# Eight-core attention and feed-forward block: another order for the opening loads, projections and splits

## The chip, the cores and the metric

One Trainium2 chip, eight cores, one program on all of them. Each core takes half of the query rows of one of four sequences. The metric is the device time in microseconds of the slowest core, for one launch. Engines: PE is TensorE, DVE is VectorE, ACT is ScalarE, POOL is GpSimd, SP is SyncE, which only issues DMAs here.

## What is computed

The reference, cut to what matters (x is 4 x 1024 x 128 in float32, 16 heads of 64):

```python
x = x + layernorm(attention(layernorm(x), wq, wk, wv, wo))
x = x + layernorm(ffn(layernorm(x), w_gate, w_up, w_down))
# attention: q, k, v = x @ w.T per head; causal softmax(q @ k.T / 8) @ v; concat @ wo.T
# ffn: (silu(x @ wg.T) * (x @ wu.T)) @ wd.T, weights int32 / 127, hidden 384
```

## The kernel before

Every float32 factor is split into a float16 high part and a float16 low part (names in _hi and _lo), and a product is made of three float16 matmuls. ScalarE writes the high part of a projection from PSUM. The low part is PSUM times scale minus the high part, and VectorE makes it. For three projections named in STAGED, ScalarE also copies the PSUM bank to a float32 buffer in SBUF (out_sb, zn and x1 are borrowed for that), and GpSimd makes the low part from there; this frees VectorE and the bank.

The work on a core is a list of items, START, then a loop over heads, then END. All engines walk it; VectorE has a list of its own for the opening, START_DVE. The items are:

- ("s", h, c): head h's scores for the row maxima, bank c of five, two banks in turn (s_ps). VectorE reduces each to part_max (L981). After c=4 it joins two parts (L986) and scales the result (L991): neg_max(h).
- ("misc", "m", h, 0): TensorE turns neg_max to a row, ScalarE copies it beside the queries (L821). All ("st", h, j) of the head need it.
- ("st", h, j): the transposed scores of slot j. ScalarE takes the exponential (p_f, L835) and its high part (p_hi, L844); GpSimd makes the low part p_lo (L1182), for some slots VectorE (L1004). ("pv", h, i) multiplies by the values. ScalarE may not write p_f of the next head before p_lo of this one is made.
- ("misc", "k"|"q", u, half): projections of the keys (two halves) and queries of pair u, that is heads 2u and 2u+1. SyncE copies them by DMA from k_hi, k_lo, q_hi and q_lo to the stacked buffers ks_all and qs_all. For pair 0 there is no DMA: the projections kd and qd write there directly, with doubled weights.
- ("misc", "v", g, i): values of four heads for two key tiles (v_ext).
- GpSimd prepares the weights of each pair: scale, high, low (L1171, L1173, L1175), in POOL_ORDER. Those of pair 0 come first by small loads on ScalarE's queue.

FIRST_BANKS says in which PSUM bank each of the first projections lies; a projection waits until the previous one in its bank has been read. GpSimd's own order after pair 0's weights is written out at the end of its block: weights of wv for pair 1, then xv (x of the first tile with some key columns weighted), the ones column, the other two weights of pair 1, the identity in float16, the three staged low parts, wk of pair 2, and then p_lo as the items ask for it.

SyncE first issues all loads: x in two halves, the identity, the constant spare rows of stacked buffer 0, the weights of pairs 1 to 7 of wk, wq and wv, the key masks, spare 1, w_o, spare 2, the feed-forward weights and the residual rows xo; then the stacking of each pair when its projections are there.

## Time and profile before

| what | us |
|---|---|
| median of the runs of this kernel (183.65 and 184.37) | 184.01 |
| the profiled execution | 183.06 |
| its slowest core, core 1 (span) | 181.3 |
| spans of the eight cores | 178.3 to 181.3 |

The profile is of one execution. A span is from the first to the last instruction of a core. Busy shares of core 1 over its span: PE 83%, DVE 86%, ACT 71%, POOL 61%. Shares over the whole span mix stages, so the sections below look at stretches. Times within a trace count from the start of the core's own span.

### The profile page before, as it was taken

Reading aid. Unit: us, or ns where it says so; the run is one execution under the profiler, and the core shown is the slowest. Engines: PE = TensorE matmul, PEld = TensorE weight load, DVE = VectorE, ACT = ScalarE, POOL = GpSimd, SP = SyncE. Lnnn points to the kernel's source line nnn. Section 1 sums busy time; section 2 is a strip of 40 time slices with the busy share of each in tenths; the row PEclk is TensorE's granted clock in tenths of the full one; section 3 lists DMA queues with packets and bytes.
Section 4 is the critical chain, followed back from the end, with each engine's and each line's share of the span. In section 5 each row is a group of like instructions: output and inputs, shape, how many; then the busy total and the mean of one; then the engine's idle time right before and its main releaser. Section 6 shows DMA issues by size and latency. Waiting matters only on the chain.

```text
span 181.3 us, 4815 instructions; the slowest of 8 cores (178.3 to 181.3 us)
## 1 busy us (share of the span) xinstructions
PE 150.2 (83%) x1706; PEld 106.5 (59%) x1706; DVE 155.2 (86%) x371; ACT 128.1 (71%) x263; POOL 111.0 (61%) x162
## 2 busy tenths in 40 slices
PE   7269968698899989979988998899898694899740
PEld 2033525367667866857677676758686584763530
DVE  1594889899999998999999899989998979567683
ACT  4024769687979979896997799698978863243812
POOL 1263829687958876993797699466668626033331
PEclk9965999999999999999999999999999999699975
DMA  4999997538305800930363066009300000000001
GB/s 125 174 300 219 210 211 174 119 79 199 77 4 130 191 1 7 232 87 4 87 160 75 0 162 150 17 21 223 81 4 0 0 4 0 4 2 2 4 0 58
DMA packets 13177, 16.28 MB, mean 90 GB/s; under 512 B 1632, under 2 KB 9184, under 8 KB 13152
## 3 DMA queue, kind: packets, MB, share of 16 engines
q1 hardware_dynamic: 12720, 15.77, 37.0%
q8 instruction: 14, 0.23, 0.7%
q10 hardware_dynamic: 432, 0.20, 0.6%
q14 instruction: 11, 0.09, 0.3%
HBM read 5.60 MB, written 0.26 MB: 32 GB/s over the span
## 4 chain that ended last, share of the span: by engine, by line
DVE 44%; PE 35%; issue 7%; DMA 6%; ACT 3%; POOL 3%; SPq 0%; DVEq 0%; ACTq 0%
DVE part_max L981 15%; PE o_ps L690 4%; DMA x_sb<-xk 4%; PE st_ps L652 4%; DVE v_ext L963 3%; PE s_ps L629 3%; DVE o_n L1026 3%; PE st_ps L654 3%; DVE part_max L986 3%; DMA ks_all<-k_lo 2%; PE o_ps L696 2%; DVE k_lo L963 2%; DVE neg_max L991 2%; POOL rstd L1143 2%; PE misc_ps L577 2%
## 5 line engine op out<-in xcount | busy, mean ns | idle before, releaser
L1182 POOL TENSOR_TENSOR p_lo<-p_f,p_hi 128x448 f16<-128x448 f32 (+1 forms) x69 | 74.2, 1085 | 31.3 <-ACT p_hi L844 25.3
L981 DVE TENSOR_REDUCE part_max<-s_ps 128x1 f32<-128x512 f32 (+1 forms) x80 | 53.1, 680 | 1.8 <-PE s_ps L629 1.0
L835 ACT ACTIVATE p_f<-st_ps 128x448 f32<-128x448 f32 (+1 forms) x80 | 44.8, 563 | 13.4 <-PE st_ps L655 12.6
L844 ACT CAST p_hi<-p_f 128x448 f16<-128x448 f32 (+1 forms) x76 | 44.3, 582 | 0.0
L652 PE MATMUL st_ps<-qs_all,ks_all 128*128 128x512 f16 (+7 forms) x128 | 32.9, 286 | 0.0
L690 PE MATMUL o_ps<-v_ext,p_hi 128*128 128x129 f16 x270 | 29.5, 220 | 0.0
L654 PE MATMUL st_ps<-qs_all,ks_all 65*128 65x448 f16 (+6 forms) x112 | 29.1, 274 | 0.0
L696 PE MATMUL o_ps<-v_ext,p_lo 128*128 128x65 f16 x300 | 29.0, 193 | 0.0
L690 PEld LDWEIGHTS o_ps<-v_ext,p_hi 128*128 128x128 f16 x270 | 23.0, 97 | 3.4
L629 PE MATMUL s_ps<-ks_all,qs_all 128*128 128x512 f16 (+1 forms) x64 | 20.5, 325 | 4.6 <-DMA ks_all<-k_lo 2.2
L655 PE MATMUL st_ps<-qs_all,ks_all 128*128 128x64 f16 x128 | 23.4, 193 | 0.0
L696 PEld LDWEIGHTS o_ps<-v_ext,p_lo 128*128 128x128 f16 x300 | 23.3, 97 | 0.0
L1143 POOL TENSOR_TENSOR rstd<-veps,minus_half 128x2 f32<-128x2 f32 (+1 forms) x8 | 6.4, 794 | 17.1 <-DVE veps L928 17.1
L655 PEld LDWEIGHTS st_ps<-qs_all,ks_all 128*128 128x128 f16 x128 | 12.6, 98 | 5.2
L631 PE MATMUL s_ps<-ks_all,qs_all 128*128 128x128 f16 x128 | 14.8, 218 | 0.3 <-DVE part_max L981 0.3
L652 PEld LDWEIGHTS st_ps<-qs_all,ks_all 128*128 128x128 f16 x128 | 11.9, 97 | 2.3 <-ACT qs_all L821 0.5
L654 PEld LDWEIGHTS st_ps<-qs_all,ks_all 65*128 65x128 f16 x112 | 10.9, 97 | 0.9
L631 PEld LDWEIGHTS s_ps<-ks_all,qs_all 128*128 128x128 f16 x128 | 10.0, 97 | 2.3 <-DVE part_max L981 0.6
L629 PEld LDWEIGHTS s_ps<-ks_all,qs_all 128*128 128x128 f16 x64 | 6.1, 97 | 8.7 <-issue 3.7
L577 PE MATMUL misc_ps<-ident,neg_max 128*1 128x128 f16 x56 | 5.4, 218 | 6.3 <-DVE neg_max L991 3.3
L991 DVE TENSOR_SCALAR neg_max<-part_max 128x4 f16<-128x4 f32 x16 | 10.0, 624 | 0.6
L1175 POOL TENSOR_TENSOR w_lo<-w_raw,w_hi 128x128 f16<-128x128 f32 x21 | 9.0, 430 | 1.8
(234 smaller groups left out, 369.0 us busy)
## 6 DMA issues: line engine op xcount, KB each, us to landing
ks_all<-k_hi SPq DMA_DIRECT2D x14, 256.0 KB, 3.7
qs_all<-q_hi SPq DMA_DIRECT2D x14, 192.0 KB, 3.7
ks_all<-k_lo SPq DMA_DIRECT2D x14, 128.0 KB, 3.0
qs_all<-aux_q SPq DMA_DIRECT2D x3, 384.0 KB, 10.3
qs_all<-q_hi SPq DMA_DIRECT2D x14, 64.0 KB, 3.6
qs_all<-q_lo SPq DMA_DIRECT2D x14, 64.0 KB, 2.1
ks_all<-aux_k SPq DMA_DIRECT2D x3, 256.0 KB, 11.7
x_sb<-xk SPq DMA_DIRECT2D x2, 256.0 KB, 5.3
```

The source lines that it names most:

```text
L629: last = mm(o[:, 0:full * P], q[:, 0, rows], k[:, 0, t0 * P:(t0 + full) * P], start=True, stop=True)
L631: last = mm(o[:, (t - t0) * P:(t - t0 + 1) * P], q[:, 1 + t % 2, rows], k[:, 1, t * P:(t + 1) * P], start=True, stop=True)
L652: mm(o, k[:, 0, key], q[:, 0, q0:ROWS], start=True, stop=False)
L654: mm(o[:, GROUP:], k[0:HEAD + 1, 1, key], q[0:HEAD + 1, 3, q1:ROWS], start=False, stop=False)
L655: last = mm(o[:, 0:GROUP], k[:, 1, key], q[:, 3, q0:q1], start=False, stop=True)
L690: mm(o, chunk(p_hi, t), value(t)[:, 0:WIDE], start=start, stop=False)
L696: return mm(o[:, HEAD:] if i else o, chunk(p_lo, t), value(t)[:, HEAD:WIDE], start=False, stop=stop)
L835: nc.scalar.activation(p_f[:, j, 0:SLOT_WIDTH[j]], st_ps[:, (h * NS + j) % 2, 0:SLOT_WIDTH[j]], ACT.Exp).then_inc(exp_done, 1)
L844: nc.scalar.copy(slot_part(p_hi, h, j), p_f[:, j, 0:SLOT_WIDTH[j]]).then_inc(hi_done["act"], 1)
L981: nc.vector.tensor_reduce(part_max[:, h % 2, cols], s_ps[:, n % 2, 0:len(parts) * keys].rearrange("p (i k) -> p i k", k=keys), AX_X, ALU.m ...
L991: ts(neg_max[:, h % 2, :], part_max[:, h % 2, 2:6], 1.0 / MAX_UNIT, None, ALU.mult).then_inc(neg_max_made, 1)
L1182: gp.tensor_tensor(slot_part(p_lo, h, j), p_f[:, j, 0:SLOT_WIDTH[j]], slot_part(p_hi, h, j), ALU.subtract).then_inc(lo_done["pool"], 1)
```

## The change

Three things. First, the weights of pair 1 (64 KB each of wk, wq, wv) are loaded by DMAs of their own on ScalarE's queue, after its warm-up activation, with semaphores w_second_in, and GpSimd splits them one by one in the order wk, wq, wv before xv. The large loads hold pairs 2 to 7 only, come after spare 1, and are waited for before wk of pair 2. Second, in START the keys and queries of pair 1 are projected between the score banks of head 0, and the value projections v(0,0) and v(0,1) move between head 1's; STAGED becomes k(1,1), q(1,0), v(0,0), so that q_lo(1,0) is made by GpSimd and v_lo(0,1) by VectorE, and the bank table follows. Third, SyncE issues w_o, spare 2, the feed-forward weights and xo (second_loads) only after it has stacked pair 1.

TensorE, from s(0,2) on, before (s_ps is a score bank; the six st_ps rows are v(0,1), the last is k(1,0)) and after:

```order
L629 MATMUL s_ps<-ks_all,qs_all 128x256
L631 MATMUL s_ps<-ks_all,qs_all 128x128 x2
L542 MATMUL st_ps<-w_hi,xT_hi 128x256
L543 MATMUL st_ps<-w_lo,xT_hi 128x256
L544 MATMUL st_ps<-w_hi,xT_lo 128x256
L542 MATMUL st_ps<-w_hi,xT_hi 128x256
L543 MATMUL st_ps<-w_lo,xT_hi 128x256
L544 MATMUL st_ps<-w_hi,xT_lo 128x256
L631 MATMUL s_ps<-ks_all,qs_all 128x128 x4
L629 MATMUL s_ps<-ks_all,qs_all 128x256
L631 MATMUL s_ps<-ks_all,qs_all 128x128 x2
L542 MATMUL o_ps<-xT_hi,w_hi 128x512
```

```order
L640 MATMUL s_ps<-ks_all,qs_all 128x256
L642 MATMUL s_ps<-ks_all,qs_all 128x128 x2
L553 MATMUL o_ps<-xT_hi,w_hi 128x512
L554 MATMUL o_ps<-xT_lo,w_hi 128x512
L555 MATMUL o_ps<-xT_hi,w_lo 128x512
L642 MATMUL s_ps<-ks_all,qs_all 128x128 x4
L553 MATMUL st_ps<-xT_hi,w_hi 128x512
L554 MATMUL st_ps<-xT_lo,w_hi 128x512
L555 MATMUL st_ps<-xT_hi,w_lo 128x512
L640 MATMUL s_ps<-ks_all,qs_all 128x256
L642 MATMUL s_ps<-ks_all,qs_all 128x128 x2
L553 MATMUL st_ps<-xT_hi,w_hi 128x512
```

k(1,0) (o_ps) and k(1,1) (st_ps) now stand before s(0,3) and s(0,4), where v(0,1) stood before s(0,3) and nothing before s(0,4); the last row after is q(1,0).

GpSimd, the last rows before the first p_lo. Before (the first three rows are wq of pair 1) and after:

```order
L1171 TENSOR_SCALAR w_raw<-w_raw 128x128
L1173 CAST w_hi<-w_raw 128x128
L1175 TENSOR_TENSOR w_lo<-w_raw,w_hi 128x128
L1203 CAST ident<-ident 128x128
L1189 TENSOR_TENSOR v_ext<-out_sb,v_ext 128x8x64
L1189 TENSOR_TENSOR v_ext<-zn,v_ext 128x8x64
L1189 TENSOR_TENSOR k_lo<-x,k_hi 128x512
L1171 TENSOR_SCALAR w_raw<-w_raw 128x128
L1173 CAST w_hi<-w_raw 128x128
L1175 TENSOR_TENSOR w_lo<-w_raw,w_hi 128x128
L1182 TENSOR_TENSOR p_lo<-p_f,p_hi 128x512
```

```order
L1210 TENSOR_TENSOR xv_hi<-xT_hi,key_cols_sb 128x128
L1211 TENSOR_TENSOR xv_lo<-xT_lo,key_cols_sb 128x128
L1212 CAST v_ext<-key_ones_sb 128x64
L1214 CAST ident<-ident 128x128
L1202 TENSOR_TENSOR k_lo<-out_sb,k_hi 128x512
L1202 TENSOR_TENSOR q_lo<-zn,q_hi 128x512
L1202 TENSOR_TENSOR v_ext<-x,v_ext 128x8x64
L1184 TENSOR_SCALAR w_raw<-w_raw 128x128
L1186 CAST w_hi<-w_raw 128x128
L1188 TENSOR_TENSOR w_lo<-w_raw,w_hi 128x128
L1195 TENSOR_TENSOR p_lo<-p_f,p_hi 128x512
```

The weights of pair 1 moved ahead of xv. The staged low parts were v(0,0), v(0,1), k(1,1) and are k(1,1), q(1,0), v(0,0); both lists end with wk of pair 2 and p_lo(0,0).

VectorE, head 1's reductions after k_lo(1,0), before and after:

```order
L963 SCALAR_TENSOR_TENSOR k_lo<-o_ps,k_hi 128x512
L981 TENSOR_REDUCE part_max<-s_ps 128x1 x2
L981 TENSOR_REDUCE part_max<-s_ps 128x2
L981 TENSOR_REDUCE part_max<-s_ps 128x1
L986 TENSOR_TENSOR part_max<-part_max 128x2
L991 TENSOR_SCALAR neg_max<-part_max 128x4
L963 SCALAR_TENSOR_TENSOR q_lo<-misc_ps,q_hi 128x512
L963 SCALAR_TENSOR_TENSOR v_ext<-y_ps,v_ext 128x8x64
L963 SCALAR_TENSOR_TENSOR v_ext<-misc_ps,v_ext 128x8x64
```

```order
L976 SCALAR_TENSOR_TENSOR k_lo<-o_ps,k_hi 128x512
L994 TENSOR_REDUCE part_max<-s_ps 128x1 x2
L994 TENSOR_REDUCE part_max<-s_ps 128x2
L976 SCALAR_TENSOR_TENSOR v_ext<-misc_ps,v_ext 128x8x64
L994 TENSOR_REDUCE part_max<-s_ps 128x1
L999 TENSOR_TENSOR part_max<-part_max 128x2
L1004 TENSOR_SCALAR neg_max<-part_max 128x4
L976 SCALAR_TENSOR_TENSOR v_ext<-y_ps,v_ext 128x8x64
L976 SCALAR_TENSOR_TENSOR v_ext<-misc_ps,v_ext 128x8x64
```

One operation changed its place and kind: q_lo(1,0) stood behind the scaled maxima of head 1, v_lo(0,1) stands before the last reduction of that head. The length of the list is the same.

The diff:

```diff
--- before.py
+++ after.py
@@ -108,7 +108,7 @@
     for n, w in ((7, 1), (10, 0), (6 if u % 2 else 13, 2)):
         POOL_WEIGHTS[divmod(2 * (u - 3) * NS + n, NS)] = (w, u)
 POOL_WEIGHTS = dict(sorted(POOL_WEIGHTS.items()))
-POOL_ORDER = [(2, 1), (1, 1), (0, 1), (1, 2)] + list(POOL_WEIGHTS.values())
+POOL_ORDER = [(1, 1), (0, 1), (2, 1), (1, 2)] + list(POOL_WEIGHTS.values())
 
 
 OUTPUT_WEIGHTS = {("st", 2, 2): 0, ("st", 6, 2): 1, ("st", 9, 2): 2, ("st", 12, 2): 3}
@@ -135,20 +135,22 @@
 
 START = (
     misc_items(("x", 0, 0), ("x", 1, 0), ("kd", 0, 0), ("kd", 0, 1), ("qd", 0, 0), ("kd", 1, 0), ("kd", 1, 1))
-    + [("s", 0, 0), ("s", 0, 1)] + misc_items(("v", 0, 0), ("qd", 1, 0)) + [("s", 0, 2)] + misc_items(("v", 0, 1))
-    + [("s", 0, 3), ("s", 0, 4)] + misc_items(("k", 1, 0), ("m", 0, 0), ("k", 1, 1)) + [("st", 0, 0), ("s", 1, 0)]
-    + [("st", 0, 1), ("s", 1, 1)] + misc_items(("q", 1, 0)) + [("st", 0, 2), ("s", 1, 2)]
-    + [("st", 0, 3), ("s", 1, 3), ("st", 0, 4), ("s", 1, 4)] + misc_items(("v", 0, 2), ("m", 1, 0), ("v", 0, 3))
+    + [("s", 0, 0), ("s", 0, 1)] + misc_items(("qd", 1, 0)) + [("s", 0, 2)] + misc_items(("k", 1, 0))
+    + [("s", 0, 3)] + misc_items(("k", 1, 1)) + [("s", 0, 4)] + misc_items(("q", 1, 0), ("m", 0, 0))
+    + [("st", 0, 0), ("s", 1, 0), ("st", 0, 1), ("s", 1, 1)] + misc_items(("v", 0, 0)) + [("st", 0, 2), ("s", 1, 2)]
+    + misc_items(("v", 0, 1)) + [("st", 0, 3), ("s", 1, 3), ("st", 0, 4), ("s", 1, 4)]
+    + misc_items(("v", 0, 2), ("m", 1, 0), ("v", 0, 3))
 )
 
 START_DVE = (
     misc_items(("x", 0, 0), ("x", 1, 0), ("kd", 0, 0), ("kd", 0, 1), ("qd", 0, 0)) + [("s", 0, c) for c in range(NM)]
     + misc_items(("kd", 1, 0), ("kd", 1, 1), ("qd", 1, 0)) + [("s", 1, 0)] + misc_items(("k", 1, 0))
-    + [("s", 1, 1), ("s", 1, 2), ("s", 1, 3), ("s", 1, 4)] + misc_items(("q", 1, 0), ("v", 0, 2), ("v", 0, 3))
-    + misc_items(("v", 0, 0), ("v", 0, 1), ("k", 1, 1), ("m", 0, 0), ("m", 1, 0)) + [("st", 0, j) for j in range(NS)]
+    + [("s", 1, 1), ("s", 1, 2), ("s", 1, 3)] + misc_items(("v", 0, 1)) + [("s", 1, 4)]
+    + misc_items(("v", 0, 2), ("v", 0, 3))
+    + misc_items(("v", 0, 0), ("q", 1, 0), ("k", 1, 1), ("m", 0, 0), ("m", 1, 0)) + [("st", 0, j) for j in range(NS)]
 )
 
-STAGED = [("v", 0, 0), ("v", 0, 1), ("k", 1, 1)]
+STAGED = [("k", 1, 1), ("q", 1, 0), ("v", 0, 0)]
 assert sorted(START) == sorted(START_DVE)
 
 
@@ -207,7 +209,7 @@
 
 
 
-FIRST_BANKS = [0, 1, 2, 3, 4, 5, 0, 2, 1, 3, 4, 2, 3, 0, 5, 4, 1]
+FIRST_BANKS = [0, 1, 2, 3, 4, 5, 0, 1, 4, 2, 3, 2, 0, 1, 5, 4, 0]
 BANK = FIRST_BANKS + [n % 2 for n in range(len(FIRST_BANKS), len(MISC) - 1)] + [2]
 
 
@@ -337,6 +339,7 @@
 
         x_in = [sem("x_in0"), sem("x_in1")]
         w_first_in = [sem(f"w_first_in{w}") for w in range(3)]
+        w_second_in = [sem(f"w_second_in{w}") for w in range(3)]
         w_in = [sem(f"w_in{w}") for w in range(4)]
         xo_in, f_in, const_in, key_in = (sem(n) for n in ("xo_in", "f_in", "const_in", "key_in"))
         spare_in = [sem(f"spare_in{b}") for b in range(K_BUFS)]
@@ -471,17 +474,20 @@
                              ).then_inc(spare_in[b], 16)
 
             spare(0)
-            for w in FIRST_WEIGHTS:
-                sp.dma_start(w_raw[:, w, 1:, :].rearrange("p u c -> p (u c)"), (wq, wk, wv)[w][:, P:]).then_inc(w_in[w], 16)
             sp.dma_start(key_cols_sb[:, :], key_cols).then_inc(key_in, 16)
             sp.dma_start(key_ones_sb[:, :], key_ones).then_inc(key_in, 16)
             spare(1)
-            sp.dma_start(w_raw[:, 3, :, :].rearrange("p u c -> p (u c)"), wo).then_inc(w_in[3], 16)
-            spare(2)
-            for f, src in enumerate((wg, wu, wd)):
-                sp.dma_start(f_int[:, f, :], src).then_inc(f_in, 16)
-            sp.dma_start(xo_sb[:, :, :], xo.rearrange("(i p) d -> p i d", p=P)).then_inc(xo_in, 16)
-
+            for w in FIRST_WEIGHTS:
+                sp.dma_start(w_raw[:, w, 2:, :].rearrange("p u c -> p (u c)"), (wq, wk, wv)[w][:, 2 * P:]
+                             ).then_inc(w_in[w], 16)
+
+            def second_loads():
+
+                sp.dma_start(w_raw[:, 3, :, :].rearrange("p u c -> p (u c)"), wo).then_inc(w_in[3], 16)
+                spare(2)
+                for f, src in enumerate((wg, wu, wd)):
+                    sp.dma_start(f_int[:, f, :], src).then_inc(f_in, 16)
+                sp.dma_start(xo_sb[:, :, :], xo.rearrange("(i p) d -> p i d", p=P)).then_inc(xo_in, 16)
 
             for u in range(1, PAIRS):
                 b = u % K_BUFS
@@ -511,15 +517,20 @@
                 queries_high(0)
                 if u == 1:
                     sp.wait_ge(misc_lo, lo_count(misc_at("k", u, 0)))
-                    sp.wait_ge(staged_lo, len(STAGED))
+                    sp.wait_ge(staged_lo, STAGED.index(("k", 1, 1)) + 1)
                 else:
                     sp.wait_ge(misc_lo, lo_count(misc_at("k", u, 1)))
                 keys_low(0)
                 queries_high(1)
                 keys_low(1)
-                sp.wait_ge(misc_lo, lo_count(misc_at("q", u, 0)))
+                if u == 1:
+                    sp.wait_ge(staged_lo, STAGED.index(("q", 1, 0)) + 1)
+                else:
+                    sp.wait_ge(misc_lo, lo_count(misc_at("q", u, 0)))
                 for h in range(2):
                     sp.dma_start(qs[b][h][0:HEAD, 3, :], q_lo[rows(h), u % 2, :]).then_inc(q_lo_stacked[b][h], 16)
+                if u == 1:
+                    second_loads()
 
             for m in range(2):
                 sp.wait_ge(out_ready, m + 1)
@@ -793,6 +804,8 @@
 
             act.wait_ge(const_made, 1)
             nc.scalar.activation(warm[:, :], minus_half[:, :], ACT.Exp)
+            for w in FIRST_WEIGHTS:
+                act.dma_start(w_raw[:, w, 1, :], (wq, wk, wv)[w][:, P:2 * P]).then_inc(w_second_in[w], 16)
 
             for n, w in enumerate(FIRST_WEIGHTS):
                 act.wait_ge(w_scaled, n + 1)
@@ -1189,21 +1202,20 @@
                 gp.tensor_tensor(lo, stage(*task), hi, ALU.subtract).then_inc(staged_lo, 1)
 
             for w in FIRST_WEIGHTS:
-                pool.wait_ge(w_in[w], 16)
-            weights(2, 1)
+                pool.wait_ge(w_second_in[w], 16)
+                weights(w, 1)
 
             pool.wait_ge(key_in, 32)
             pool.wait_ge(misc_lo, lo_count(misc_at("x", 0, 0)))
             gp.tensor_tensor(xv_hi[:, :], xT_hi[:, 0, :], key_cols_sb[:, :], ALU.mult).then_inc(xv_made, 1)
             gp.tensor_tensor(xv_lo[:, :], xT_lo[:, 0, :], key_cols_sb[:, :], ALU.mult).then_inc(xv_made, 1)
             gp.tensor_copy(v_ext[:, :, :, 2 * HEAD].rearrange("p b t -> p (b t)"), key_ones_sb[:, :]).then_inc(ones_made, 1)
-            weights(1, 1)
-            weights(0, 1)
             pool.wait_ge(const_in, 16)
             gp.tensor_copy(ident16[:, :], ident[:, :]).then_inc(ident16_made, 1)
-            staged_low("v", 0, 0)
-            staged_low("v", 0, 1)
-            staged_low("k", 1, 1)
+            for task in STAGED:
+                staged_low(*task)
+            for w in FIRST_WEIGHTS:
+                pool.wait_ge(w_in[w], 16)
             weights(1, 2)
             pending = None
             for item in ITEMS:
```

## Rows read from the trace of the kernel before

**Rows 1.** The page's first line, of core 1.

```profile
span 181.3 us, 4815 instructions; the slowest of 8 cores (178.3 to 181.3 us)
```

**Rows 2.** Core 1: stretch, length, busy time (instructions), clock, DMA share, GB/s.

```profile
18.00:26.00 8.00, 6.37 (x44) 3.23 (x43) 7.05 (x13) 5.34 (x11) 5.28 (x12) 1.00 1.05 221
...
60.00:100.00 40.00, 36.67 (x493) 28.86 (x491) 39.24 (x82) 35.09 (x73) 30.36 (x46) 1.00 0.38 89
```

**Rows 3.** Core 1, VectorE in time: start, us, line, output<-input, idle before.

```profile
8.12 0.87 DVE L918 BATCH_NORM_STATS2 bst<-x_sb 128x6 f32<-128x128 f32 x4 [2.08 <-DMA x_sb<-xk]
...
19.93 0.47 DVE L968 COPY qs_all<-qs_all 64x1024 f16<-64x1024 f16 x1
...
22.26 1.29 DVE L981 TENSOR_REDUCE part_max<-s_ps 128x2 f32<-128x512 f32 x2 [0.19 <-PE s_ps L631]
23.58 0.75 DVE L986 TENSOR_TENSOR part_max<-part_max 128x2 f32<-128x2 f32 x1
...
27.71 0.70 DVE L968 COPY qs_all<-qs_all 64x1024 f16<-64x1024 f16 x1
...
31.87 0.16 DVE L986 TENSOR_TENSOR part_max<-part_max 128x2 f32<-128x2 f32 x1
32.06 0.19 DVE L991 TENSOR_SCALAR neg_max<-part_max 128x4 f16<-128x4 f32 x1
32.17 0.68 DVE L963 SCALAR_TENSOR_TENSOR q_lo<-misc_ps,q_hi 128x512 f16<-128x512 f32 x1
...
34.21 0.69 DVE L963 SCALAR_TENSOR_TENSOR v_ext<-misc_ps,v_ext 128x512 f16<-128x512 f32 x1 [0.77 <-ACT v_ext L826]
...
35.42 1.29 DVE L981 TENSOR_REDUCE part_max<-s_ps 128x1 f32<-128x512 f32 x2
36.92 0.69 DVE L963 SCALAR_TENSOR_TENSOR k_lo<-misc_ps,k_hi 128x512 f16<-128x512 f32 x1 [0.20 <-ACT k_hi L826]
...
47.51 1.09 DVE L991 TENSOR_SCALAR neg_max<-part_max 128x4 f16<-128x4 f32 x1
...
49.77 1.27 DVE L981 TENSOR_REDUCE part_max<-s_ps 128x1 f32<-128x512 f32 x2
```

**Rows 4.** Core 0, VectorE: the reduction of s(0,2).

```profile
21.50 0.69 DVE L981 TENSOR_REDUCE part_max<-s_ps 128x1 f32<-128x512 f32 x1 [1.55 <-PE s_ps L631]
```

**Rows 5.** Core 0, GpSimd: the first weight split of pair 1.

```profile
17.26 0.30 POOL L1171 TENSOR_SCALAR w_raw<-w_raw 128x128 f32<-128x128 f32 x1 [6.65 <-DMA w_raw<-wv]
```

**Rows 6.** Core 1, GpSimd: one staged v_lo and two places with p_lo.

```profile
23.20 1.12 POOL L1189 TENSOR_TENSOR v_ext<-zn,v_ext 128x512 f16<-128x512 f32 x1 [0.72 <-ACT zn L828]
...
29.46 2.15 POOL L1182 TENSOR_TENSOR p_lo<-p_f,p_hi 128x512 f16<-128x512 f32 x2
...
47.42 2.15 POOL L1182 TENSOR_TENSOR p_lo<-p_f,p_hi 128x512 f16<-128x512 f32 x2
```

**Rows 7.** Core 1, SyncE's queue: the first key loads of pair 2.

```profile
38.48 1.27 SPq L495 DMA_DIRECT2D ks_all<-k_hi  x2
```

**Rows 8.** Core 1, ScalarE: the copy of wv's first pair.

```profile
11.04 0.30 ACT L799 CAST w_hi<-w_raw 128x128 f16<-128x128 f32 x1 [5.52 <-POOL w_raw L1149]
```

**Rows 9.** Core 1, TensorE: end of s(0,4), first two matmuls of k(1,0).

```profile
22.25 0.28 PE L631 MATMUL s_ps<-ks_all,qs_all 128*128 128x128 f16 x2
22.36 0.38 PE L542 MATMUL o_ps<-xT_hi,w_hi 128*128 128x512 f16 x1
22.57 0.38 PE L543 MATMUL o_ps<-xT_lo,w_hi 128*128 128x512 f16 x1
```

**Rows 10.** Core 1, groups of VectorE: count, busy us, mean ns, idle before.

```profile
L991 DVE TENSOR_SCALAR neg_max<-part_max 128x4 f16<-128x4 f32 x16 | 10.0, 624 | 0.6
...
L986 DVE TENSOR_TENSOR part_max<-part_max 128x2 f32<-128x2 f32 x16 | 8.6, 535 | 0.5
```

**Rows 11.** Core 1, DMA issues of the first 3 us: KB, us to landing.

```profile
w_raw<-wv ACTq DMA_DIRECT2D x1, 64.0 KB, 6.8
```

**Rows 12.** Core 7: 27 to 29 us, columns as in rows 2.

```profile
27.00:29.00 2.00, 2.00 (x7) 0.91 (x7) 1.58 (x4) 1.33 (x4) 1.85 (x3) 0.50 0.62 131
```

## The prediction

> **What bounds the kernel now.** I read the cores first, then the busy time by stretch, then the opening instruction by instruction. The profiled execution took 183.06 us; the slowest core, core 1, spans 181.3 [rows 1], so 1.76 us lie around the span. The kernel's median is 184.01, 0.95 above the profiled execution. The fastest core spans 178.3 [rows 1]: eight cores with the same program differ by 3 us.
>
> Between 60 and 100 us VectorE is busy 39.24 of 40 us [rows 2]. In the heads after the opening VectorE is therefore the bound, and nothing there is touched: a gain or loss must be made before core 1 starts the row maxima of head 2, s(2,0), at 35.42 [rows 3], and whatever VectorE wins or loses by then is carried to the end.
>
> What paces the opening differs by core. On core 1 the second half of x lands late: its statistics start at 8.12 [rows 3]. By the time it needs pair 1's weights they are there. On core 0 x is earlier, but VectorE idles 1.55 us before s(0,2) (21.50) [rows 4], because TensorE has the value projection v(0,0) in front of it, and GpSimd had waited 6.65 us for the large weight loads before it could split wv for pair 1 at 17.26 [rows 5]. The same 1.55 us stand on cores 2 and 7, 0.99 on core 3; cores 1, 4, 5, 6 show 0 to 0.39. So two groups of cores arrive at head 2 at about the same time for different reasons.
>
> A second thing is to be seen in the small operations of VectorE. Join and scaling of the maxima (L986, L991) take 0.16 and 0.19 at 31.87 and 32.06, but the join of head 0 takes 0.75 (23.58 to 24.33) [rows 3]: GpSimd's v_lo began at 23.20 and ran 1.12, to 24.32 [rows 6]. At 47.51 the scaling takes 1.09, to 48.60 [rows 3], with a GpSimd p_lo started at 47.42, the first of two in 2.15 [rows 6]. The small operation ends when GpSimd's instruction ends. The Trainium skill ("SBUF — State Buffer", Who interferes with whom) says that the two engines share a port pair, taken exclusively for a whole instruction by whichever issues first; both rows agree with it.
>
> **The change, part by part**, for core 1.
>
> (a) Pair 1's weights by separate 64 KB loads on ScalarE's queue, split by GpSimd first. Core 1 did not wait for them before s(0,2): 0. On cores 0, 2, 7 it removes up to 1.55 us. ScalarE issues three loads more ahead of its first copies, at most 1.9 us if each takes half of the 1.27 of SyncE's two [rows 7]. The copy of wv's first pair ran at 11.04 after 5.52 idle [rows 8], and nothing before it is on the way to x: the idle time is the cover, so 0. If that cover were gone it would cost up to 1.9.
>
> (b) Head 0's banks. k(1,0) takes the place of v(0,1) before s(0,3), same length. But k(1,1) now stands before s(0,4). Three matmuls of 512 columns, 0.21 apart [rows 9], are 0.64. s(0,4) was complete at 22.25+0.28=22.53 [rows 9], and VectorE came to it at 22.26+0.61=22.87 [rows 3], a slack of 0.34. So +0.30.
>
> (c) Join of head 0. GpSimd's v_lo no longer runs there: 0.75 becomes 0.16, -0.59. Against it stands the first staged task, now k_lo(1,1). Counted from the end of k(1,1)'s matmuls, ScalarE's two copies put GpSimd's start at about +1.20, and the reduction and join put VectorE's scaling at +1.16. That is a tie. I take the win; lost, the scaling waits 1.0 instead of 0.17 and the term is +0.2 to +0.4.
>
> (d) The head-1 copies. The first runs 0.70 with GpSimd at work and 0.47 in head 0 [rows 3]; GpSimd is idle there after the change: -0.2.
>
> (e) q_lo(1,0) leaves VectorE for GpSimd, v_lo(0,1) comes to it: the count is the same, but the place is not. q_lo stood behind neg_max(1) (32.17, next one 0.60 later), where VectorE afterwards idles 0.77 for v(0,3), which TensorE can only make behind m(1,0), which needs neg_max(1) [rows 3]. v_lo(0,1) stands before neg_max(1), so 0.60 moves from covered time onto the path: +0.6. Bounds: 0 if VectorE had to wait for s(1,4) anyway, +0.6.
>
> (f) GpSimd's backlog. v_lo(0,0) is now projected behind st(0,1), so GpSimd does it, the split of wk for pair 2, and then p_lo(0,0) and p_lo(0,1) about 1.6 to 2.5 us later than the 29.46 of before [rows 6]. These two p_lo then lie where VectorE joins and scales head 1, instead of three short weight operations. Floor: 0.16+0.19=0.35 as now, +0. Ceiling: both held in turn for the length of two p_lo, 2.15 [rows 6], +1.8. I take the mean over the 16 heads, 0.535+0.624=1.16 [rows 10], less 0.35: +0.8, since those heads have p_lo there as this one will.
>
> (g) Pair 1's keys and queries are stacked earlier. Before, s(2,0) is complete just before VectorE gets to it at 35.42: the transfer is covered by VectorE's own work and its going is worth nothing, except for 0.20 idle before k_lo(2,0) at 36.92, whose projection stood behind it [rows 3]: -0.2.
>
> (h) Late loads behind pair 1's stacking. w_o, the third spare, the three feed-forward weights and xo are 1984 KB; at the 221 GB/s of 18 to 26 us [rows 2] some 9 us of transfer. SyncE gets to them near 33, they end near 42. Pair 2's keys are issued from 38.48 [rows 7] and queue behind them; head 4's first maxima are reduced at 49.77 [rows 3]. That leaves some 3 us after a stacking of 4: 0.
>
> Sum for core 1: +0.30 -0.59 -0.2 +0.6 +0.8 -0.2 = +0.71, so 183.06+0.71=183.77. For a core like 0 it is 0.71-1.55=-0.8. Since the slowest core counts, and in the profiled run that is the one with the late x, the forecast is **183.8 us**, 0.2 below the median of before: no change.
>
> **Rivals.** (1) The weights' wait paces most executions. The profiled one is 0.95 faster than the median; if the others are slow by a late weight load and x is not late on any core, then the slowest core is one like 0 or 3 and gains 0.8 to 1.5, and cores whose TensorE clock fell after the wait gain more: core 7 had 0.50 of full speed, that is 1.2 GHz, from 27 to 29 us [rows 12]. 183.06+0.71-1.55: **182.2**. For it: five of eight cores show the wait or the fallen clock. Against: core 1.
>
> (2) Slower: the shared port at head 1. GpSimd's p_lo(0,0) and p_lo(0,1) run back to back; the join waits for the first, the scaling for the whole second. Then (f) is +1.8, and with the tie of (c) lost (+0.3 for -0.59) the sum is 0.30+0.3-0.2+0.6+1.8-0.2=+2.6: **185.7**. It decides when join of head 1 starts later than the start of p_lo(0,0). For it: 47.51 shows exactly this. Against: a core ahead of GpSimd's backlog meets the short weight operations. The skill's rule named above (whoever issues first holds the pair throughout) would by itself choose this case for any core whose join falls in that pair.
>
> (3) The loads collide. Six loads of 64 KB on ScalarE's queue share the engines with x: the last of the three now, wv, takes 6.8 us to land [rows 11], about as long as x's second half. If the three more hold x back by their own 192 KB at 221 GB/s, that is 0.9; or pair 2's keys come after 49.77. 183.8+0.9 to +2: **185**. The skill ("DMA: Bandwidth & Descriptors", Queues, rings and completion order) says that an engine takes turns between the rings of the two issuers, which speaks for this. Against: ScalarE's ring is already busy for as long as x is underway, so the added loads stand behind wv.
>
> (4) Nothing reaches the end, since each core's wait is replaced by an equal one: **184.0**.
>
> **How the numbers follow.** Forecast 0.45 (its own range 182.9 to 184.7), rival 1 0.27, rival 2 0.12, rival 3 0.06, rival 4 0.10. The range takes in rival 1 and most of rival 2: 181.7 to 185.7. A measurement can tell about 2% here, 3.7 us, that is below 180.3 or above 187.7. Rival 1 passes it only if every core gains over 3 us: 0.05. Slower needs rivals 2 and 3 together: 0.03. Same: 0.92.
>
> **What the changed profile would show.** No wait of GpSimd for wv near 17, and no 1.55 idle before s(0,2) on any core (a). VectorE's join of head 0 at 0.16 and a scaling of either 0.17 or about 1 (c). L986 and L991 of head 1 above 0.35 together, with p_lo(0,0) beside them (f). VectorE idle for over 1 us before v_lo(0,3) (e). SyncE's first keys of pair 1 near 24 instead of 26.4, no wait for k_lo before s(2,0), and none for keys before head 4 (g, h). s(2,0) on the slowest core at about 36, and about 34.7 on a core whose x is early. I would be wrong if the span follows something other than s(2,0), for instance if TensorE's clock in the last 30 us fell on other cores than now, which moves a core's end by over a microsecond, or if a head after the second shows VectorE waiting for TensorE.

## The result and the profile after

The changed kernel takes 186.81 us (median of 11 runs, 184.82 to 189.08) against 183.56 for the kernel before, measured beside it (10 runs, 182.88 to 185.99). The ratio is 1.016, 95% interval 1.011 to 1.021: slower, with an interval that reaches just past the 2% that the forecast named, and above the end of its range, 185.7. Ratios here and below leave out slow executions (over 1.5% above the fastest of their kernel, or with one half of the chip slowed), while the medians are of all, and the profiled one, at 187.86, counts as slow. The plain quotient of the two medians is 1.018.

First the page's first line, which answers to rows 1, then four cores of the list of cores.

```profile
span 186.1 us, 4818 instructions; the slowest of 8 cores (178.7 to 186.1 us)
```

```profile
core 0: 178.7 us, clock 0.967
...
core 3: 186.1 us, clock 0.927
core 4: 184.2 us, clock 0.945
...
core 7: 182.6 us, clock 0.947
```

The cores are spread over 7.4 us instead of 3. The fastest is where the fastest was (178.3); three are late, and those three show the lowest clocks. So look for something that strikes some cores only.

VectorE of core 3 in time (start, length, line, output and input, idle time before), answering to rows 3:

```profile
20.24 0.69 DVE L994 TENSOR_REDUCE part_max<-s_ps 128x1 f32<-128x512 f32 x1 [0.68 <-PE s_ps L640]
...
23.03 0.69 DVE L994 TENSOR_REDUCE part_max<-s_ps 128x2 f32<-128x512 f32 x1 [0.18 <-PE s_ps L642]
...
24.62 0.16 DVE L999 TENSOR_TENSOR part_max<-part_max 128x2 f32<-128x2 f32 x1
...
32.71 0.71 DVE L999 TENSOR_TENSOR part_max<-part_max 128x2 f32<-128x2 f32 x1
33.46 0.97 DVE L1004 TENSOR_SCALAR neg_max<-part_max 128x4 f16<-128x4 f32 x1
...
36.38 0.69 DVE L976 SCALAR_TENSOR_TENSOR v_ext<-misc_ps,v_ext 128x512 f16<-128x512 f32 x1 [1.37 <-ACT v_ext L839]
...
37.52 1.28 DVE L994 TENSOR_REDUCE part_max<-s_ps 128x1 f32<-128x512 f32 x2
...
52.27 1.38 DVE L994 TENSOR_REDUCE part_max<-s_ps 128x1 f32<-128x512 f32 x2
...
55.54 0.69 DVE L994 TENSOR_REDUCE part_max<-s_ps 128x1 f32<-128x512 f32 x1 [1.14 <-PE s_ps L642]
...
61.74 0.68 DVE L994 TENSOR_REDUCE part_max<-s_ps 128x1 f32<-128x512 f32 x1
```

From head 0's first reduction to head 2's it takes 37.52-20.24=17.28 us, where core 1 before took 16.10. From there to head 5's (61.74) it takes 24.22, where the cores before took 20.9 to 21.1. With a first reduction 0.92 later (20.24 against 19.32) and 0.38 less behind head 5 this is the 4.8 between the two slowest spans: 0.92+1.18+3.08-0.38. The largest term lies in a stretch that the prediction had called untouched.

The reason is on TensorE of core 3, and on SyncE's queue (late loads from 33.81, pair 2's keys from 41.20, which answers to rows 7):

```profile
34.57 0.38 PE L588 MATMUL o_ps<-ident,neg_max 128*1 128x128 f16 x4 [2.60 <-DVE neg_max L1004]
```

```profile
51.59 0.38 PE L640 MATMUL s_ps<-ks_all,qs_all 128*128 128x512 f16 x1 [2.24 <-DMA ks_all<-k_lo]
```

```profile
33.81 0.57 SPq L486 DMA_DIRECT2D w_raw<-wo  x1
...
37.47 0.44 SPq L490 DMA_DIRECT2D xo_sb<-xo  x1
41.20 1.29 SPq L501 DMA_DIRECT2D ks_all<-k_hi  x2
```

Time from issue to landing, first of pair 2's high keys on core 3, then of the same on core 1 before, then of head 4's low keys on core 3, for which TensorE waited, then of xo on core 3:

```profile
ks_all<-k_hi SPq DMA_DIRECT2D x2, 256.0 KB, 7.8
```

```profile
ks_all<-k_hi SPq DMA_DIRECT2D x2, 256.0 KB, 3.5
```

```profile
ks_all<-k_lo SPq DMA_DIRECT2D x1, 128.0 KB, 7.1
```

```profile
xo_sb<-xo SPq DMA_DIRECT2D x1, 256.0 KB, 10.5
```

xo is issued at 37.47 and lands near 48; the high keys are issued at 41.20 into that, take 7.8 instead of 3.5, and land near 49.0. TensorE came to s(4,0) at 51.59-2.24=49.35, 2.9 ahead of VectorE's 52.27, and stood there for head 4's low keys: issued at 44.43, they land at 51.5, after 7.1 us where the same transfer on core 1 before took 4.2. Whether it is the order in the queue or the shared rate that holds the keys back, no run separates. The Trainium skill ("DMA: Bandwidth & Descriptors", Queues, rings and completion order) says that each DMA engine takes the descriptors of a ring in the order of the ring; the keys, which land behind xo here and take 7.8 for 3.5, agree.

The windows show the second half of the price (stretch, length, busy time of the five engines, granted clock, DMA share, GB/s; core 3):

```profile
46.00:50.00 4.00, 3.34 (x42) 2.65 (x39) 3.91 (x11) 3.64 (x9) 3.09 (x6) 1.00 1.08 216
50.00:52.00 2.00, 0.41 (x6) 0.32 (x7) 1.99 (x3) 0.85 (x2) 2.00 (x2) 1.00 0.62 150
52.00:56.00 4.00, 4.00 (x48) 3.40 (x46) 2.73 (x5) 2.47 (x5) 0.06 (x1) 0.65 0.01 2
...
60.00:100.00 40.00, 37.53 (x494) 28.87 (x492) 39.23 (x84) 35.51 (x75) 31.64 (x46) 1.00 0.45 105
```

Behind the wait the granted clock is 0.65 over four microseconds, most of them at the lower level of 1.2 GHz, TensorE is busy all of them, and VectorE, busy 39.2 of 40 us from 60 on as in rows 2, waits for it. The same pair stands on core 4 (wait 2.86) and core 7 (2.85). Cores 0, 2 and 5 don't wait, and cores 1 and 6 wait 1.64 and 1.82 with no fall. The Trainium skill ("TensorE: Matmul & The Clock Gate", HAM oscillation) describes a wait for a DMA that drops the clock for the work behind it; cores 3, 4 and 7 agree, with waits of 2.24 to 2.86 us, shorter than the 3 to 5 us of its example.

### The profile page after: what moved, and what is told of

Read it like the earlier page. It is cut to its first block, busy times and chain, and to the rows that moved or that the text cites. A ratio compares the mean times of both kernels' runs of the same rounds, so it can differ in the third digit from the quotient of the medians.

```text
span 186.1 us, 4818 instructions; the slowest of 8 cores (178.7 to 186.1 us)
## 1 busy us (share of the span) xinstructions
PE 153.5 (82%) x1706; PEld 109.1 (59%) x1706; DVE 156.2 (84%) x371; ACT 128.0 (69%) x263; POOL 110.4 (59%) x162
## 4 chain that ended last, share of the span: by engine, by line
DVE 39%; PE 36%; DMA 8%; ACT 7%; issue 6%; POOL 2%; SPq 0%; DVEq 0%; ACTq 0%
DVE part_max L994 12%; PE o_ps L701 5%; PE st_ps L663 4%; DMA x_sb<-xk 4%; DMA ks_all<-k_lo 4%; DVE part_max L999 3%; PE st_ps L665 3%; DVE v_ext L976 3%; PE s_ps L640 3%; PE o_ps L707 2%; DVE k_lo L976 2%; DVE o_n L1039 2%; DVE neg_max L1004 2%; PE misc_ps L553 2%; POOL rstd L1156 2%
## 5 line engine op out<-in xcount | busy, mean ns | idle before, releaser
L663 PE MATMUL st_ps<-qs_all,ks_all 128*128 128x512 f16 (+7 forms) x128 | 33.4, 289 | 1.0 <-ACT qs_all L834 1.0
L701 PE MATMUL o_ps<-v_ext,p_hi 128*128 128x129 f16 x270 | 30.5, 224 | 0.0
L707 PE MATMUL o_ps<-v_ext,p_lo 128*128 128x65 f16 x300 | 29.9, 196 | 0.0
L665 PE MATMUL st_ps<-qs_all,ks_all 65*128 65x448 f16 (+6 forms) x112 | 29.6, 278 | 0.0
L701 PEld LDWEIGHTS o_ps<-v_ext,p_hi 128*128 128x128 f16 x270 | 23.6, 100 | 3.4
L640 PE MATMUL s_ps<-ks_all,qs_all 128*128 128x512 f16 (+1 forms) x64 | 21.1, 336 | 4.6 <-DMA ks_all<-k_lo 2.2
L707 PEld LDWEIGHTS o_ps<-v_ext,p_lo 128*128 128x128 f16 x300 | 24.0, 99 | 0.0
L642 PEld LDWEIGHTS s_ps<-ks_all,qs_all 128*128 128x128 f16 x128 | 10.3, 99 | 2.1
L1004 DVE TENSOR_SCALAR neg_max<-part_max 128x4 f16<-128x4 f32 x16 | 10.8, 673 | 0.6
L640 PEld LDWEIGHTS s_ps<-ks_all,qs_all 128*128 128x128 f16 x64 | 6.3, 100 | 8.0 <-issue 4.3
L976 DVE SCALAR_TENSOR_TENSOR v_ext<-misc_ps,v_ext 128x512 f16<-128x512 f32 x14 | 9.6, 683 | 1.4 <-ACT v_ext L839 1.4
```

The source lines that it names most:

```text
L640: last = mm(o[:, 0:full * P], q[:, 0, rows], k[:, 0, t0 * P:(t0 + full) * P], start=True, stop=True)
L642: last = mm(o[:, (t - t0) * P:(t - t0 + 1) * P], q[:, 1 + t % 2, rows], k[:, 1, t * P:(t + 1) * P], start=True, stop=True)
L663: mm(o, k[:, 0, key], q[:, 0, q0:ROWS], start=True, stop=False)
L665: mm(o[:, GROUP:], k[0:HEAD + 1, 1, key], q[0:HEAD + 1, 3, q1:ROWS], start=False, stop=False)
L701: mm(o, chunk(p_hi, t), value(t)[:, 0:WIDE], start=start, stop=False)
L707: return mm(o[:, HEAD:] if i else o, chunk(p_lo, t), value(t)[:, HEAD:WIDE], start=False, stop=stop)
```

## Experiments

Cuts in the code are marked by three dots. "s(a,0) to s(b,0)" is the time on VectorE between the first reductions of two heads, and ranges are over the eight cores of the profiled execution. Ratios are to the kernel before, run beside each.

### The late loads: e1, e2, e4, e11

**e1_late_loads_first**, the changed kernel with the late loads back ahead of everything:

```diff
+            second_loads()
...
-                if u == 1:
-                    second_loads()
```

> The changed kernel with one part undone: w_o, spare 2, the feed-forward weights and xo are issued with the first loads again, behind the large weight loads. Theory A (these loads stand in the queue before pair 2's keys, TensorE stalls for k_lo at s(4,0) and its clock then falls; 3 to 4 us on the cores where the opening is late): no wait of TensorE for k_lo before head 4, its clock at full speed from 46 to 60 us, and 183 to 184.5 us, the kernel before within 0.5%. Theory B (the three 64 KB loads on ScalarE's queue hold back x): no change against the changed kernel, 186 to 187. Theory C (the new order of projections itself is slower up to s(2,0)): also 186 to 187, with s(2,0) minus s(0,0) above 17 us and nothing lost afterwards.

Measured: 184.95, ratio 1.012 (1.007 to 1.017). No wait for pair 2's keys over 0.8 us on any core, but the loss is not gone, and the time lies above the 183 to 184.5 of theory A. Core 1, the slowest, waits for pair 1's instead:

```profile
36.53 1.01 PE L640 MATMUL s_ps<-ks_all,qs_all 128*128 128x512 f16 x2 [1.31 <-DMA ks_all<-k_lo]
```

Core 7 waits 1.14 in the same place, and these two show the half clock from 33 to 40 us. Pair 1's low keys take 5.5 to 8.2 us to land (the middle of a core's two issues); before they took 2.3 to 3.4.

**e2_split_late_loads**, some of them behind pair 1's stacking, the rest behind pair 2's:

```diff
+            def third_loads():
...
+                if u == 2:
+                    third_loads()
```

> The changed kernel, but behind pair 1's stacking only w_o and spare 2 (1152 KB) are issued; the feed-forward weights and xo (832 KB) follow behind pair 2's stacking. Theory A: pair 2's keys wait behind 1152 KB instead of 1984 KB, at 220 GB/s 3.8 us less, so the wait of TensorE for k_lo at s(4,0) (1.8 to 2.9 us in the changed kernel) goes on every core: 183 to 184.5. Theories B and C: 186 to 187.

Measured: 183.04, ratio 1.000 (0.996 to 1.005). No core waits for keys, and s(4,0) to s(5,0) is 6.8 on all of them. The whole loss goes with the place of four loads, 832 of the 1984 KB.

**e4_before_late_loads_moved**, the kernel before with this part of the change alone:

```diff
+            def second_loads():
...
+                if u == 1:
+                    second_loads()
```

> The kernel before with one part of the change alone: w_o, spare 2, the feed-forward weights and xo are issued only behind pair 1's stacking. There the stacking ends some 3 us later than in the changed kernel (36.3 against 33 us), so theory A expects the wait for k_lo at s(4,0) on all cores, longer than in the changed kernel (4 to 5 us), TensorE's clock at half speed behind it, and 187 to 190 us. Theories B and C: as the kernel before, 183 to 184.

Measured: 190.11, ratio 1.039 (1.030 to 1.048). Worse than with the new order, since pair 1 is stacked later there. All eight cores wait for pair 2's keys, 3.4 to 5.9 us, and fall to half the clock behind it. Core 4, the wait and then a window:

```profile
52.71 0.59 PE L633 MATMUL s_ps<-ks_all,qs_all 128*128 128x512 f16 x1 [5.86 <-DMA ks_all<-k_lo]
```

```profile
54.00:56.00 2.00, 2.00 (x16) 1.04 (x14) 0.86 (x3) 1.24 (x3) 0.00 (x0) 0.50 0.00 0
```

**e11_before_split_late_loads**, the same split as e2 in the old order:

> The kernel before with its late loads moved as in e2: w_o and spare 2 behind pair 1's stacking, feed-forward weights and residual rows behind pair 2's. Order of projections and weights as before. Tells what the split of the loads is worth without the new order. Theory A (only the bytes ahead of pair 2's keys matter, here 1.1 MB fewer than in e4): no wait of TensorE for pair 2's keys over 0.5 us, s(2,0) to s(5,0) 21.0, time 183.3 to 184.3, within 0.4 percent of before. Rival: the order of before stacks pair 1 some 2 us later than the changed one, so w_o and spare 2 (640 KB) are enough to hold pair 2's keys back: a wait of 1 to 2 us and 185 to 186.

Measured: 187.27, ratio 1.011 (1.006 to 1.017), and waits for pair 2's keys of 1.1 to 3.3 us on six cores. The medians of all executions are 187.27 and, beside it, 183.67. The rival held in kind, with waits above its 1 to 2: where pair 1 is stacked later, even w_o and spare 2 (1152 KB, not the 640 that I had written) are too much in between.

### ScalarE's queue: e3

**e3_second_weights_on_sp**: the three loads of pair 1's weights on SyncE's queue.

```diff
-                act.dma_start(w_raw[:, w, 1, :], ...).then_inc(w_second_in[w], 16)
+                sp.dma_start(w_raw[:, w, 1, :], ...).then_inc(w_second_in[w], 16)
```

> The changed kernel, but pair 1's weights are loaded by SyncE, behind x and the identity and before spare 0, instead of by ScalarE's queue. Theory B: x's second half lands as before the change (statistics at 5.7 to 8.1, mean 6.6 us over the cores) and 183.5 to 185. Theory A: unchanged, 185.5 to 187.5, with the wait for k_lo at s(4,0) on some cores. Theory C: unchanged as well.

Measured: 186.25, ratio 1.012 (1.002 to 1.022), with the wait for pair 2's keys still there (3.1 us on core 5, the slowest). x's second half comes to VectorE at 6.1 to 7.5 us instead of 5.8 to 8.9, which one execution each can't separate. The wait is there without the loads on ScalarE's queue, so that queue does not cause it; whether it costs some tenths besides, the wide interval can't tell. The profile shows the same pair of wait and fallen clock on cores 1, 5 and 6 (waits of 4.58, 3.08 and 2.51 us), so that the reading above does not hang on one profile.

### The clock behind the wait: e8

**e8_filler_before_head4**, the changed kernel with unread matmuls where TensorE stands:

```diff
+                if (h, c) == (4, 0):
+                    for d in range(10):
+                        mm(s_ps[:, n % 2, :], w_hi[:, 0, 1, :], xT_hi[:, 0:4, :]..., start=True, stop=True)
```

> The changed kernel with ten more matmuls of 512 columns, whose result nothing reads, in the score bank of s(4,0), ahead of TensorE's wait for pair 2's keys: 2.1 us of work, which fills most of the 1.6 to 2.9 us wait. The late loads stay where the change puts them, so the keys land as late as before. If the fall of the granted clock behind the wait is the larger part of the loss: clock 1.00 from 50 to 56 on every core, s(4,0) to s(5,0) falls from 9.5 to 9.7 to about 7 on the cores that wait, time 184 to 185. If the wait itself is the loss: s(2,0) to s(5,0) stays over 24 on those cores, time 186 to 187. On a core that doesn't wait the matmuls cost up to 1 us, since TensorE idles about 0.7 of 2 us there.

Measured: 184.57, ratio 1.009 (1.004 to 1.013). Core 5, the slowest, in the stretch of the wait:

```profile
50.00:52.00 2.00, 2.00 (x32) 1.47 (x32) 1.53 (x3) 0.96 (x2) 0.00 (x0) 1.00 0.06 14
52.00:56.00 4.00, 4.00 (x53) 2.88 (x51) 3.81 (x10) 3.66 (x9) 1.96 (x2) 1.00 0.02 4
```

No core falls between 42 and 56 us. s(4,0) to s(5,0) is 7.6 to 8.1 on every core, against 9.5 to 9.7 on the three that fell in the changed kernel and 6.8 to 7.4 on its others. The high keys land as late as before the edit (8.2 us on core 5). One core is like those that fell: TensorE of core 5 comes to the matmuls at 46.97, and head 4's low keys land near 49.8, so that it would have stood 2.8. Its s(4,0) to s(5,0) is 8.13, against 9.67 on cores 4 and 7 of the changed kernel, which stood 2.9, and 6.79 with no wait: of 2.9 us lost there, 1.5 are back. So the clock was somewhat more than half of the price, in one core of one execution; the time, 2.2 below that of the changed kernel, goes the same way. Cores 1 and 6 of the changed kernel, which stood 1.64 and 1.82 with no fall, lose 0.5 and 0.7 there. On cores with little or no wait the matmuls themselves cost 0.8.

### The later maxima of head 1: e5, e6, e7, e9, e10, e13, e17

e2 has another wait, the 2.60 for neg_max(1). On seven of its eight cores the clock is half for 3.4 us behind it, and s(1,0) to s(2,0) takes 10.0 to 11.0; before it took 8.3 to 8.8.

**e5_v_low_behind_scaling**, e2 with step (e) undone:

```diff
-    + [("s", 1, 1), ("s", 1, 2), ("s", 1, 3)] + misc_items(("v", 0, 1)) + [("s", 1, 4)]
-    + misc_items(("v", 0, 2), ("v", 0, 3))
+    + [("s", 1, 1), ("s", 1, 2), ("s", 1, 3), ("s", 1, 4)]
+    + misc_items(("v", 0, 1), ("v", 0, 2), ("v", 0, 3))
```

> The kernel of e2 (late loads split) with one move: VectorE makes v_lo(0,1) behind head 1's scaling, not before its last reduction. In e2 TensorE waits 2.60 us for neg_max(1) on most cores, and its granted clock is 0.50 for some 3 us after. Theory C (the order of the opening delays neg_max(1), my step (e)): the 0.60 leaves the path, TensorE's wait falls to 2.0, VectorE's idle time before v_lo(0,3) falls from 1.53 to about 0.3 since v_lo(0,1) fills it, s(2,0) starts 0.5 to 0.7 earlier after s(1,0) than the 10.1 of e2; time 182.2 to 182.7, ratio 0.995 to 0.998. Rival D (VectorE's idle time there is given back by later idle time, as before s(2,0) and k_lo(2,0)): s(1,0) to s(2,0) stays 10.1, time as e2, 183.0.

Measured: 182.01, ratio 0.996 (0.992 to 1.000). TensorE's wait is 1.6, the clock falls behind it on one core, s(1,0) to s(2,0) is 9.4 on six. The other two had fallen earlier, behind TensorE's wait of 1.01 before st(0,0), and take 10.7 and 10.9. Repeated as **e17_e5_again**:

> The kernel of e5 once more, beside e16 on the same chip, since its gain of 0.41 percent had an interval that ends at 0.03 percent. Expected again 0.992 to 1.000 of before, about 182 to 182.8; if the gain was chance, 1.000 or above.

Measured: 182.83, ratio 0.997 (0.992 to 1.001). In its profile five cores fall at that first place and take 10.5 to 10.8, and only three show 9.4. So 0.4 and 0.3 percent, each at the edge of what can be told, and neither apart from e2's 1.000.

**e6_last_values_first**, e5 with v(0,3) projected ahead of the maxima's row:

> e5 and also v(0,3) projected before the row of head 1's maxima, so that TensorE works 0.65 us of its wait and VectorE's v_lo(0,3) needs not stand behind neg_max(1). Theory C: TensorE's wait falls to 1.3 to 1.4, no idle time of VectorE before v_lo(0,3), granted clock 1.00 from 30 to 38 on nearly all cores, s(1,0) to s(2,0) 8.8 to 9.2; time 181.4 to 182.3, faster than before by 0.7 to 1.4 percent. Rival D: the maxima's row is then later by 0.65 and st(1,0) with it, so that idle time moves to s(2,0): time 182.7 to 183.2.

Measured: 182.68, ratio 0.998 (0.994 to 1.002). The wait is 0.96 and s(1,0) to s(2,0) 8.4 to 8.8, but the time is not the 181.4 to 182.3 of theory C: st(1,0) now waits 0.91 for the copy of the row, and the clock fell on six cores. Core 4, after the two short waits:

```profile
34.00:38.00 4.00, 4.00 (x33) 2.34 (x32) 2.94 (x6) 2.73 (x6) 3.17 (x6) 0.79 1.00 257
```

What was won before head 2 was lost behind it: s(2,0) to s(4,0) is 15.3 to 15.4 on those six, 14.0 on the two that did not fall. Two waits under a microsecond, close together, did what the one of 1.6 did on one core of six.

**e7_filler_before_maxima**, e2 with ten unread matmuls ahead of that row:

> e2 with ten more matmuls of 512 columns, whose result nothing reads, ahead of the row of head 1's maxima, where TensorE otherwise waits 2.60 us for neg_max(1): 2.1 us of them. It takes away the idle time and nothing else. If the granted clock falls because of the idle time and the fall costs (theory C, part two): clock 1.00 from 30 to 38, v(0,3), st(1,0) and s(2,0) run at full speed, s(1,0) to s(2,0) falls from 10.1 to 9.4 to 9.7 and s(2,0) to s(4,0) from 14.7 to 14.2; time 182.0 to 182.6. If the slow stretch is hidden (rival D): the clock is full, yet the time stays 183.0. If the matmuls take longer than the wait, 0.3 later.

Measured: 182.73, ratio 0.999 (0.996 to 1.003). The granted clock is 1.00 from 30 to 42 us on every core, s(1,0) to s(2,0) 9.9 on seven (9.4 to 9.7 had been expected), s(2,0) to s(4,0) 14.2 on all. Core 3 of e7, then of e2:

```profile
34.00:38.00 4.00, 3.31 (x32) 2.02 (x31) 4.00 (x8) 3.01 (x6) 3.67 (x7) 1.00 0.47 101
```

```profile
34.00:38.00 4.00, 3.80 (x33) 2.14 (x31) 3.44 (x7) 2.92 (x7) 3.00 (x5) 0.84 0.54 118
```

That the fall follows the idle time is shown; that its 0.7 us reach the end is not, as the ratio can't be told from e2's.

**e9_two_fillers** and **e10_filler_with_e5** add such matmuls to e5, in both waits and in the second alone:

> e5 (late loads split, v_lo(0,1) behind head 1's scaling) and unread matmuls of 512 columns in two places where TensorE waits: four (0.84 us) before st(0,0), where it waits 1.01 us for the copy of head 0's maxima, and seven (1.47 us) before the row of head 1's maxima, where it waits 1.6 us. On two of eight cores of e5 the granted clock is at half just behind the first place and s(1,0) to s(2,0) takes 10.7 to 10.9 us instead of 9.4. If idle time of TensorE is what the fall follows, no core shows a fall between 22 and 42 us and all eight show 9.4 from s(1,0) to s(2,0): time 181.5 to 182.3, against 182.0 of e5 (0.990 to 0.995 of before); less of a gain if the cores that fell are those with an early x, as in e5, since they are not the slowest: then 182.0, same as e5. If the fall at the first place comes from something else, those cores still show it.

> e5 and the seven unread matmuls before the row of head 1's maxima alone. In e5 the clock fell between 30 and 42 us on one core of eight. Expected: on none; s(2,0) to s(4,0) 14.2 on every core; time as e5 within 0.3 us, 181.8 to 182.2, since only one core had anything to win there. The first fall, behind the wait before st(0,0), is left on one to three cores.

Measured: 182.97, ratio 0.995 (0.991 to 0.999), and 182.90, ratio 0.996 (0.993 to 1.000). In e9 no core fell between 22 and 42 us and all show 9.4; in e10 none fell either, at the first place too, so that they don't tell it apart. Neither differs from e5.

**e13_after_v_low_behind_scaling**, the edit of e5 on the changed kernel itself:

> The changed kernel with v_lo(0,1) behind head 1's scaling and the late loads where the change puts them. Tells whether the two losses found so far add. If they add (late loads +1.6 percent less what e2 took away, order 0.4 percent): TensorE's wait for neg_max(1) 1.6 instead of 2.6, waits for pair 2's keys up to 3 us on several cores as before the edit: 185.5 to 186.3, ratio 1.009 to 1.014. If TensorE reaches s(4,0) 0.6 earlier while the keys land when they did, the 0.6 is lost in a longer wait and the time stays that of the changed kernel: 186.5 to 187, ratio 1.015 to 1.019. If the stall and the fall of the clock behind the first wait were one story: 184 or below.

Measured: 186.19, ratio 1.016 (1.009 to 1.023). The interval takes in both of the first two cases. The trace speaks for the second: TensorE came earlier and stood longer, 1.9 to 5.1 us on seven cores, where five cores of the changed kernel stood 1.6 to 2.9. That the larger loss swallows the smaller is likely by this, and not shown by the time.

### The separate weights alone, and all parts together: e12, e14, e15, e16

**e12_before_separate_weights**, the kernel before with part one of the change:

```diff
-                sp.dma_start(w_raw[:, w, 1:, :]..., (wq, wk, wv)[w][:, P:]).then_inc(w_in[w], 16)
+                act.dma_start(w_raw[:, w, 1, :], ...).then_inc(w_second_in[w], 16)
...
+                pool.wait_ge(w_second_in[w], 16)
+                weights(w, 1)
```

> The kernel before with part one of the change alone: pair 1's weights in separate loads on ScalarE's queue, split by GpSimd one by one ahead of xv, the large loads behind spare 1. Order of the projections and place of the late loads as before. My step (a): the idle time of VectorE before s(0,2) (1.55 us on cores 0, 2 and 7 of the kernel before) goes on every core; a core whose x is late gains nothing. If the slowest core is the one with the late x (step (a) as forecast): 183.4 to 184, ratio 0.997 to 1.002. If the weights' wait paces most executions (my rival 1, the part of it that is left): 182 to 182.8, ratio 0.990 to 0.995. Slower, if three more splits ahead of xv hold back xv, which v(0,0) needs before s(0,2): then idle time before s(0,2) of 0.5 to 1.5 on all cores and 184.5.

Measured: 185.39, ratio 1.016 (1.010 to 1.021). None of the three cases that I had named. The idle time before s(0,2) is gone, s(0,0) to s(1,0) is 7.6 on all eight cores where it was 7.8 to 9.8, and the three cores that then wait least (0.8 us or less) have spans of 177.6 to 178.0. The other five wait 0.8 to 5.3 us for pair 1's keys, core 7 longest:

```profile
37.76 1.01 PE L631 MATMUL s_ps<-ks_all,qs_all 128*128 128x512 f16 x2 [5.32 <-DMA ks_all<-k_lo]
```

Two things meet here. The opening is faster, so pair 1 is stacked earlier (on core 7 from 24.7, before from 26.5); and the loads ahead of it end later: on core 7 xo is issued near 14 in both, and lands near 33.7 instead of 28.6. Packets and bytes of the first 14 us on core 7, before and in e12:

```profile
DMA packets 2464, 2.83 MB, mean 202 GB/s; under 512 B 237, under 2 KB 1831, under 8 KB 2464
```

```profile
DMA packets 2891, 2.38 MB, mean 170 GB/s; under 512 B 354, under 2 KB 2402, under 8 KB 2891
```

All cores show it (2.82 to 3.01 MB against 2.28 to 2.60): the three loads of short rows are added, and spare 1, also of short rows, now stands ahead of the large ones. That this is why the loads end later is read from the rows, and no run tests it by itself. e1 has the same order of first loads, and its waits for pair 1's keys fit.

**e14_separate_weights_split_loads**: e12 with the late loads split as in e2.

> e12 (order of the kernel before, pair 1's weights by separate loads) with the late loads split as in e2: w_o and spare 2 behind pair 1's stacking, feed-forward weights and residual rows behind pair 2's. In e12 four cores waited 0.8 to 5.3 us for the low keys of pair 1 and reached s(2,0) at 34.7 to 38.4, while the cores that did not wait reached it at 32.4 to 34.2 and had spans of 177.6 to 178.0. If loads that are ahead of a stacking are the whole loss: no wait for pair 1's keys on any core, s(0,0) to s(2,0) 15.9 us on all of them (16.7 in e5), waits for pair 2's keys under 1 us since pair 1 is stacked 1 to 2 us earlier than in e11; time 180.5 to 181.8, ratio 0.982 to 0.990, better than e5. Rival: w_o and spare 2 still hold pair 2's keys back, as in e11: waits of 1 to 3 us at s(4,0), 183.5 to 185.5.

Measured: 184.90, ratio 0.997 (0.993 to 1.002), the rival's case; the medians of all executions are 184.90 and, beside it, 183.56. s(0,0) to s(2,0) is 15.9 to 16.1 on all cores, no wait for pair 1's keys; five cores still wait 1.1 to 2.6 for pair 2's, and the slowest is the one that waits longest and falls.

**e15_output_weights_behind_pair2**: w_o moved behind pair 2's stacking too.

> e14 with w_o also behind pair 2's stacking, so that only spare 2 stands between pair 1's and pair 2's. If e14's waits for pair 2's keys are there and come from w_o, they go, and the time is 180.5 to 181.5. Against it: ScalarE waits for w_o before it splits it behind head 2's slots, and everything behind that wait on ScalarE (the exponentials) stands still: if w_o lands later than ScalarE comes to it, a wait of ScalarE for w_o of up to 2 us near 45 us, and 182 to 184.

Measured: 185.99, ratio 1.013 (1.008 to 1.018). The wait for keys is gone but for 0.83 on one core, and the one that had been named against it took its place, longer than the 2 us expected. ScalarE of core 1 splits w_o in between its exponentials:

```profile
50.83 0.42 ACT L818 ACTIVATE w_hi<-w_raw 128x256 f16<-128x256 f32 x1 [5.17 <-DMA w_raw<-wo]
```

**e16_output_weights_split_later**, e15 and one number:

```diff
-OUTPUT_WEIGHTS = {("st", 2, 2): 0, ...
+OUTPUT_WEIGHTS = {("st", 4, 2): 0, ...
```

> e15 (order of the kernel before, separate weights for pair 1, only spare 2 between the stackings of pairs 1 and 2, the rest behind pair 2) with one number changed: ScalarE splits the first quarter of w_o behind slot 2 of head 4 instead of head 2, some 16 us later. In e15 ScalarE waited 4.9 to 5.2 us for w_o there (core 1, core 2) with all exponentials behind it, and no core waited over 0.9 us for pair 2's keys. If loads ahead of a stacking, and a reader that comes before its load, are the whole loss: no wait of ScalarE for w_o, none over 1 us for keys, s(0,0) to s(2,0) 15.9 and s(2,0) to s(5,0) 21.0 us on every core; time 180.5 to 181.8, ratio 0.982 to 0.990 of before, better than e5. Rival: a core with the late x still sets the time as in every kernel here, and the gain stays below 0.7 percent: 182.3 or more.

Measured: **181.87** (181.34 to 182.14), ratio 0.988 (0.984 to 0.991), 1.2 percent faster than before, clear of 1 though under the 2% named above, and faster than the changed kernel. No wait for keys or w_o over 0.8 us, no fall between 22 and 56 us on any core, and s(2,0) to s(5,0) is 20.5 on all, 0.4 less than on any core before, since VectorE's part of the split, 0.73, left this stretch. The core with the latest x:

```profile
core 2: 180.1 us, clock 0.961
```

```profile
34.00:38.00 4.00, 3.49 (x24) 1.57 (x20) 3.23 (x7) 3.02 (x6) 2.43 (x4) 1.00 0.74 163
```

Its x comes to VectorE at 9.67, 1.5 later than on core 1 before [rows 3], and its span is still 1.2 shorter. It does without the new order of the projections. Two things differ from e14 at once here, the place of w_o and that of its first split, and what each is worth alone is not known.

## Why the prediction was wrong

**Step (h) failed.** Its term was 0; it measured +3.1 on the slowest core, and e2 takes away the whole loss by issuing 832 of the 1984 KB one stacking later. Two of its numbers fell. "They end near 42": SyncE comes to these loads at 33.81, near the 33 taken, but xo lands near 48, 14 us later and not 9, with pair 2's keys moving in the same stretch from 41.20 on. And "head 4's first maxima are reduced at 49.77" is VectorE's need, while TensorE, in order, comes to s(4,0) 2.9 ahead; when it stands there, everything behind it stands. The kernel before has this too: TensorE of core 1 begins s(4,0) at 46.68, 3.1 ahead of that 49.77. "A stacking of 4" held if it is counted from the end of the loads, since head 4's low keys land 3.5 behind xo. The slack of "some 3 us" was 49.77 less 46; on core 3 it is 49.35 less 51.5, that is -2.2. Rival 3 named this collision as its second half, priced at most +2 and given 0.06. What it lacked was the fall of the clock, somewhat more than half of the price in e8.

**Step (a)** holds as forecast within its own kernel: no 1.55 before s(0,2) on core 0, whose reduction, the second of the two in the first row below, answers to rows 4, and GpSimd waits 0.61 for wv instead of 6.65 [rows 5]:

```profile
17.54 1.33 DVE L994 TENSOR_REDUCE part_max<-s_ps 128x1 f32<-128x512 f32 x2
```

```profile
13.26 0.30 POOL L1184 TENSOR_SCALAR w_raw<-w_raw 128x128 f32<-128x128 f32 x1 [0.61 <-DMA w_raw<-wv]
```

ScalarE's cover held too: on core 3, 5.84 idle before its copy at 11.77, against 5.52 at 11.04 [rows 8]. What its 0 left out is that the part has a price in the first loads, which e12 brings out as 1.6 percent and the change hid by moving the late loads away: e1, with them back in their place, is still 1.2 percent slower.

**Step (b)** came out: from the reduction of s(0,3) to the join it takes 24.62-23.03=1.59 us, and took 23.58-22.26=1.32 [rows 3], +0.27 for +0.30. **Step (c)** came out as taken: head 0's join is 0.16, GpSimd starting k_lo at 24.84, 0.02 behind the scaling. **Step (d)** was a little larger: both copies take 0.41, and together they give back 0.4 for the 0.2 of the first alone. **Step (e)** is right in its place and size, +0.6 (idle 1.37 for 0.77 before v_lo(0,3)), but it has a second end: TensorE waits 2.60 for neg_max(1) instead of 0.64, and its clock falls on six of eight cores. **Step (f)** was undersized: join and scaling of head 1 are 0.71+0.97=1.68, +1.3 for +0.8 (bounds 0 and 1.8), the collision of rival 2 in part, with GpSimd here:

```profile
32.26 2.14 POOL L1195 TENSOR_TENSOR p_lo<-p_f,p_hi 128x512 f16<-128x512 f32 x2
```

**Step (g)**: instead of 0.20 idle before k_lo(2,0) there is 0.36, TensorE at half the clock. The sum up to s(2,0) was +0.71 and is +1.18 on core 3.

**Rival 1** did not come: the waits for weights went, and the median did not fall, even in e2. Some of its gain may stand in e16, 1.2 percent faster with the separate weights and no load in the way; no run takes that share by itself. **Rival 4**, an equal wait in place of each, describes e2 well, and the changed kernel not at all. My list of what would prove me wrong named "a head after the second shows VectorE waiting for TensorE", and that is the row at 55.54.

What stays open: whether the later x of core 3 (8.86) has to do with the change, since starts of x's second half overlap in all kernels here; and how large e5's gain is.

## What to carry to other kernels

A load that is moved out of the way is moved into another's: before you move one, list what is issued behind it on its queue, and price that transfer by what stands ahead of it, on the core where the loads start last. Ask for each operand when the first engine that stops for it comes, which may be microseconds ahead of the engine that bounds the kernel. And a wait of TensorE costs more than its length when the clock falls behind it: look at the granted clock after each new wait, and at several cores.

## What the runs showed of the hardware

Behind a wait of 2.60 us the clock fell on all seven cores of e2 and all six of the changed kernel that had it, behind 1.6 on one of six (e5), behind 0.96 and 0.91 close together on six (e6), and behind 1.01 on five (e17); but core 6 of e1 stood 2.60, and cores 1 and 4 of e13 2.38 and 2.82, with no fall. So the length of one wait did not settle it. Matmuls whose results nobody reads kept the clock at 1.00 in the stretch behind them on every core (e7, e8 and e9). In the first 14 us of core 7, 2891 packets carried 2.38 MB in e12 (170 GB/s) and 2464 packets 2.83 MB before (202 GB/s), with the loads in another order.
